# Deformable-sampling kernel: corner weights in PSUM, squares on ScalarE, 64-row score products, table groups ahead of the key arithmetic

### What does this kernel compute?

```python
def layer0(g):                      # attention over pixels
    value = l2norm_c(einsum('nchw,oc->nohw', g, W) + b).reshape(N, C, HW)
    f = l2norm_c(g).reshape(N, C, HW)
    att = clip(einsum('ncp,ncq->npq', f, f), 0.0) ** 2
    return einsum('ncq,npq->ncp', value, att)

def layer1(g):                      # deformable 3x3 convolution
    om = conv3x3(g, offset_w) + offset_b          # 18 offsets, 9 masks per pixel
    y0, x0 = floor(h_im), floor(w_im)             # per pixel and tap
    s = hh*hw*g[y0,x0] + hh*lw*g[y0,x0+1] + lh*hw*g[y0+1,x0] + lh*lw*g[y0+1,x0+1]
    return einsum('nckhw,ock->nohw', s * sigmoid(mask), dcn_w)

x = x + layer0(gn(x)); x = x + layer1(gn(x))
x = x + diagonal_lstm_both_ways(gn(x))
x = x + layer3(gn(x))               # as layer 1, offsets also stretched by a learned factor
```

### What was edited?

- `W4`, the corner weights, is no longer an SBUF tile for all chunks of a pair but one chunk's worth in PSUM bank 6. `positions` is cut into `place`, `split` and `index_rows`, called at k = 6, 8 and 10, and the four corner products move to a new `corner_weights` at k = 0 of the chunk that uses them.
- The fifth block of turned samples goes to bank 7 instead of 6; the value product of the preparation alternates between banks 5 and 4.
- All squares are ScalarE's; `square` on VectorE is gone.
- The keys of both images lie in plane 0 of `KEY`, and each score product runs over the 64 rows of its image. TensorE's loop over chunks is written out for the bodies with attention.
- `EARLY` is all 13 groups and `BESIDE` is empty.
- The drain is made in both sampled layers.

```diff
-        W4 = [sb(f"w4_{n}", [P, PREPS * CT, 4]) for n in range(NB)]
+        W4 = PS[:, 6, 0:4 * CT].rearrange("p (r q) -> p r q", q=4)
...
-        EARLY = range(6)
-        BESIDE = [range(6, 8), range(8, 10), range(10, 12), range(12, TJ // 2), (), (), ()]
+        EARLY = range(TJ // 2)
+        BESIDE = [()] * NCH
...
-                        if att:
-                            pool.memset(DRAIN[:, :], 0.0).then_inc(pool_drained, 1)
-                            wait_apart(pool, pool_drained, c * TPC + t + 1)
+                        pool.memset(DRAIN[:, :], 0.0).then_inc(pool_drained, 1)
+                        wait_apart(pool, pool_drained, c * TPC + t + 1)
...
-                    mm = pe.matmul(PS[0:keys(k), 2 * (k % S_BUFS) + a, 0:CH], KEY[:, a, k * P:k * P + keys(k)],
-                                   KEY[:, a, bass.ds(j * CH, CH)], start=True, stop=True)
+                    r = slice(a * C, (a + 1) * C)
+                    mm = pe.matmul(PS[0:keys(k), 2 * (k % S_BUFS) + a, 0:CH], KEY[r, 0, k * P:k * P + keys(k)],
+                                   KEY[r, 0, j * CH:(j + 1) * CH], start=True, stop=True)
...
-                if k in ACT_SQ:
-                    wait_apart(pe, weights_act, c * len(ACT_SQ) + ACT_SQ.index(k) + 1)
-                else:
-                    wait_apart(pe, weights_dve, c * len(DVE_SQ) + DVE_SQ.index(k) + 1)
+                wait_apart(pe, squared, c * QT + k + 1)
...
-                    mm = pe.transpose(PS[0:n, 5 + s // 4, (s % 4) * P:(s % 4 + 1) * P],
+                    mm = pe.transpose(PS[0:n, 5 + 2 * (s // 4), (s % 4) * P:(s % 4 + 1) * P],
...
-                with pe.Fori(0, NCH) as j:
-                    if i is None:
+                if i is None:
+                    with pe.Fori(0, NCH) as j:
                         sampling_chunk(m, b, q, None, j, False)
-                    else:
+                else:
+                    for j in range(NCH):
                         scores(i * NCH + j, j, 0)
...
-                if k in ACT_SQ:
-                    act.wait_ge(relu_done, c * QT + k + 2)
-                    act.activation(AW[0:n, k % A_BUFS], AW[0:n, k % A_BUFS], ACT.Square).then_inc(weights_act, 1)
+                act.wait_ge(relu_done, c * QT + k + 2)
+                act.activation(AW[0:n, k % A_BUFS], AW[0:n, k % A_BUFS], ACT.Square).then_inc(squared, 1)
...
-                did(v.tensor_tensor(WL[:, :, :], LO[:, 1], MS[:, :, :], ALU.mult))
-                did(v.tensor_tensor(WH[:, :, :], HI[:, 1], MS[:, :, :], ALU.mult))
+                v.tensor_tensor(WL[:, :, :], LO[:, 1], MS[:, :, :], ALU.mult)
+                v.tensor_tensor(WH[:, :, :], HI[:, 1], MS[:, :, :], ALU.mult).then_inc(coords_ready, 1)
...
+            def corner_weights(c, q):
+
+                v.wait_ge(coords_ready, q + 2)
+                flat = "p t k -> p (t k)"
                 for n, (yw, xw) in enumerate(((LO, WL), (HI, WL), (LO, WH), (HI, WH))):
-                    ins = v.tensor_tensor(W4[b][:, rows, n], yw[:, 0].rearrange(flat), xw[:, :, :].rearrange(flat), ALU.mult)
-                ins.then_inc(coords_ready, 1)
-                assert own.n == OWN, (own.n, OWN)
+                    ins = v.tensor_tensor(W4[:, :, n], yw[:, 0].rearrange(flat), xw[:, :, :].rearrange(flat), ALU.mult)
+                ins.then_inc(corners_ready, 1)
+                v.wait_ge(corners_ready, c + 1)
...
-                        v.tensor_tensor(KEY[r, a, px], G[r, px], RLEN[r, 0, :], ALU.mult)
+                        v.tensor_tensor(KEY[r, 0, px], G[r, px], RLEN[r, 0, :], ALU.mult)
...
-            def square(c, k):
-                v.wait_ge(relu_done, c * QT + k + 2)
-                w = AW[0:keys(k), k % A_BUFS]
-                v.tensor_tensor(w, w, w, ALU.mult).then_inc(weights_dve, 1)
...
-                            if k == 6 and not last:
-                                positions(q + j, j + 1, b)
-                            elif k == 6 and nxt:
-                                positions(q + j, 0, nxt[1])
+                            if k == 0:
+                                corner_weights(c, q + j - 1)
+                            to = (j + 1, b) if not last else (0, nxt[1]) if nxt else None
+                            if to and k == 6:
+                                own = Count(q + j, OWN)
+                                place(q + j, to[0], own)
+                            if to and k == 8:
+                                split(own)
+                            if to and k == 10:
+                                index_rows(*to, own)
```

More of the change, by code:

```diff
@@ L783, in normalize_for_sampling, with own_step, place @@
                                 ALU.subtract, ALU.mult).then_inc(g_ready, 1)
-            def positions(q, jj, b):
-                own = Count(q, OWN)
-                rows = slice(0, CT) if isinstance(jj, int) else bass.ds(jj * CT, CT)
+            def own_step(own, ins):
+                ins.then_inc(own_dve, 1)
+                v.wait_ge(own_dve, own())
+            def place(q, jj, own):
                 tiles = slice(0, TPC) if isinstance(jj, int) else bass.ds(jj * TPC, TPC)
-                def did(ins):
-                    ins.then_inc(own_dve, 1)
-                    v.wait_ge(own_dve, own())
+                did = lambda ins: own_step(own, ins)
                 v.wait_ge(omT_ready, q + 1)
@@ L826, in positions, with split @@
                 did(v.tensor_scalar(POS[:, :], POS[:, :], 0.0, float(PW - 1), ALU.max, ALU.min))
+            def split(own):
+                did = lambda ins: own_step(own, ins)
                 did(v.tensor_copy(FI[:, :], POS[:, :]))
@@ L834, in positions, with index_rows @@
                 did(v.tensor_scalar(LO[:, :], HI[:, :], -1.0, 1.0, ALU.mult, ALU.add))
+            def index_rows(jj, b, own):
+                rows = slice(0, CT) if isinstance(jj, int) else bass.ds(jj * CT, CT)
                 flat = "p t k -> p (t k)"
-                did(v.scalar_tensor_tensor(out=IX[:, :], in0=FF[:, 0].rearrange(flat), scalar=float(PW),
-                                           in1=FF[:, 1].rearrange(flat), op0=ALU.mult, op1=ALU.add))
-                v.tensor_tensor(IU[b][:, rows], IX[:, :], K.image_row[:, :], ALU.add).then_inc(own_dve, 1)
-                own()
-                did(v.tensor_tensor(WL[:, :, :], LO[:, 1], MS[:, :, :], ALU.mult))
-                did(v.tensor_tensor(WH[:, :, :], HI[:, 1], MS[:, :, :], ALU.mult))
+                own_step(own, v.scalar_tensor_tensor(out=IX[:, :], in0=FF[:, 0].rearrange(flat), scalar=float(PW),
+                                                     in1=FF[:, 1].rearrange(flat), op0=ALU.mult, op1=ALU.add))
+                v.tensor_tensor(IU[b][:, rows], IX[:, :], K.image_row[:, :], ALU.add)
+                v.tensor_tensor(WL[:, :, :], LO[:, 1], MS[:, :, :], ALU.mult)
+                v.tensor_tensor(WH[:, :, :], HI[:, 1], MS[:, :, :], ALU.mult).then_inc(coords_ready, 1)
+                assert own.n == OWN, (own.n, OWN)
+            def positions(q, jj, b):
+                own = Count(q, OWN)
+                place(q, jj, own)
+                split(own)
+                index_rows(jj, b, own)
+            def corner_weights(c, q):
+                v.wait_ge(coords_ready, q + 2)
+                flat = "p t k -> p (t k)"
                 for n, (yw, xw) in enumerate(((LO, WL), (HI, WL), (LO, WH), (HI, WH))):
-                    ins = v.tensor_tensor(W4[b][:, rows, n], yw[:, 0].rearrange(flat), xw[:, :, :].rearrange(flat), ALU.mult)
-                ins.then_inc(coords_ready, 1)
-                assert own.n == OWN, (own.n, OWN)
+                    ins = v.tensor_tensor(W4[:, :, n], yw[:, 0].rearrange(flat), xw[:, :, :].rearrange(flat), ALU.mult)
+                ins.then_inc(corners_ready, 1)
+                v.wait_ge(corners_ready, c + 1)
             def normalize_for_attention(i):
@@ L938, in chunk @@
                 def chunk(j, last):
-                    for k in range(QT if i is not None else 3 * TPC):
-                        if m is not None and k < 3 * TPC:
+                    for k in range(3 * TPC):
+                        if m is not None:
                             c, t = m * NCH + j, k // 3
@@ L943, in chunk @@
                                 skew_pair(j)
[L944 to L947 removed]
+                            if k == 0:
[5 more added lines that the diff above has]
+                            if to and k == 8:
+                                split(own)
+                            if to and k == 10:
+                                index_rows(*to, own)
                             if k % 3 == 0:
[L949 removed]
+                                weigh_corners(c, t)
                             elif k % 3 == 1:
@@ L953, in chunk @@
                                 add_rows(c, t)
-                        if i is not None and k in DVE_SQ:
-                            square(i * NCH + j, k)
                     if i is not None:
```

24 lines of the change are left out of this document (9 added, 15 removed).

### What does the profiler show before the change?

How to read it: one execution, slowest core, us unless ns; L and a number is a source line. 1 busy time by engine, 2 the same in 40 slices (tenths; PEclk the granted TensorE clock), 3 DMA queues, 4 the chain that set the end, 5 groups by cost and what they waited for, 6 DMA issues and landing times. The chain is left out here.

```text
span 14489.8 us, 110898 instructions
## 1 busy us (share of the span) xinstructions
PE 8644.1 (60%) x26294; PEld 3625.3 (25%) x26294; DVE 6885.5 (48%) x8889; ACT 4883.7 (34%) x7671; POOL 8632.6 (60%) x7465
## 2 busy tenths in 40 slices
PE   7888887878788787852188888233332323333322
PEld 2333333323233333321044444111111111111111
DVE  3444545454544545444344444444454454444444
ACT  4444443434344444431178888111111111111100
POOL 0176775757576675767500000477777777777777
PEclk9899898989899898975599999555555555555555
DMA  0122222222222222227522222634343443433332
GB/s 7 37 84 78 87 82 82 82 81 82 81 82 81 83 84 80 85 84 175 139 56 56 58 56 56 127 98 115 97 114 101 114 114 99 115 98 98 97 94 88
DMA packets 1168915, 1277.68 MB, mean 88 GB/s; under 512 B 795967, under 2 KB 924415, under 8 KB 1164671
## 3 DMA queue, kind: packets, MB, share of 16 engines
q0 software_dynamic: 338688, 925.30, 21.6%
q1 hardware_dynamic: 815710, 347.84, 10.5%
q10 hardware_dynamic: 14368, 3.21, 0.1%
HBM read 1080.00 MB, written 195.82 MB: 88 GB/s over the span
## 5 line engine op out<-in xcount | busy, mean ns | idle before, releaser
L423 POOL DMA_INDIRECT b_gathered<-table,b_iu x3528 | 4451.0, 1262 | 1323.9 <-issue 988.5
L423 POOL DMA_INDIRECT d_gathered<-table,d_iu x3528 | 4114.3, 1166 | 1279.1 <-issue 1049.6
L518 PE MATMUL PS<-b_key 128*128 (+1 forms) x5600 | 2557.9, 583 | 18.2 <-ACT b_weights L694 7.3
L543 PE MATMUL PS<-ident,d_sample 128*128 128x128 f32 (+1 forms) x1960 | 504.2, 421 | 3229.5 <-DVE d_sample L893 2996.5
L694 ACT ACTIVATE b_weights<-PS 128x896 f32<-128x896 f32 (+1 forms) x1400 | 1281.8, 916 | 2296.3 <-PE PS L518 1886.3
L531 PE MATMUL PS<-b_weights,b_values 128*64 128x448 f32 (+1 forms) x5600 | 1466.7, 591 | 619.0 <-DVE b_weights L873 585.0
L881 DVE TENSOR_TENSOR d_gathered<-d_gathered,d_w 128x2304 f32<-128x2304 f32 x392 | 1002.6, 2558 | 1494.8 <-DMA d_gathered<-table,d_iu 1451.8
L881 DVE TENSOR_TENSOR b_gathered<-b_gathered,b_w 128x2304 f32<-128x2304 f32 x392 | 1002.2, 2557 | 1395.2 <-DMA b_gathered<-table,b_iu 1391.5
L704 ACT ACTIVATE d_sampleT<-PS 128x512 f32<-128x512 f32 x392 | 233.2, 595 | 3346.0 <-PE PS L543 2676.3
L518 PEld LDWEIGHTS PS<-b_key 128*128 128x128 f32 (+1 forms) x5600 | 994.5, 197 | 1330.5 <-issue 1325.1
L873 DVE TENSOR_TENSOR b_weights<-b_weights 128x896 f32<-128x896 f32 x672 | 731.2, 1088 | 1185.2 <-ACT b_weights L694 943.3
(11 more groups left out here) (224 smaller groups left out, 9533.6 us busy)
## 6 DMA issues: line engine op xcount, KB each, us to landing
b_gathered<-table,b_iu POOLq DMA_INDIRECT x3528
d_gathered<-table,d_iu POOLq DMA_INDIRECT x3528
l_x_and_h<-xs SPq DMA_DIRECT2D x224, 224.0 KB, 3.6
hs<-l_hT SPq DMA_DIRECT2D x224, 224.0 KB, 2.4
d_h<-hs SPq DMA_DIRECT2D x32, 1554.0 KB
table<-b_table_rows SPq DMA_DIRECT2D x208, 128.0 KB, 1.9
table<-d_table_rows SPq DMA_DIRECT2D x208, 128.0 KB
xs<-b_key SPq DMA_DIRECT2D x14, 1568.0 KB
```

The lines of the kernel that those rows point to most:

```text
L423: pool.indirect_dma_start(GB[:, g, k, :], None, tables[b], bass.IndirectOffsetOnAxis(ap=ix, axis=0)).then_inc(gathered[g], 16)
L518: mm = pe.matmul(PS[0:keys(k), 2 * (k % S_BUFS) + a, 0:CH], KEY[:, a, k * P:k * P + keys(k)], KEY[:, a, bass.ds(j * CH, CH)], start=True, ...
L543: mm = pe.transpose(PS[0:n, 5 + s // 4, (s % 4) * P:(s % 4 + 1) * P], S[:, t % 2, s * P:s * P + n], K.ident[:, :])
```

### What were the times without the change?

| | us |
|---|---|
| timed runs, median of 3 | 14365.74 (14364.51 to 14372.98) |
| the profiled execution | 14491.91 (span 14489.8) |
| TensorE busy in the span | 8644.1 (60%) |
| VectorE busy | 6885.5 (48%) |
| ScalarE busy | 4883.7 (34%) |
| GpSimd busy | 8632.6 (60%) |

### Did it help?

Run time went down by 7.1%.

The changed kernel takes **13350.69 us**, median of 3 runs (13342.79 to 13350.76), against 14365.74: a ratio of 0.929, 95% interval 0.9269 to 0.9311. Its profiled execution took 13350.69 us too (span 13348.9). The forecast of 13430 is 79 us, or 0.6%, too high; the measured time is inside its range.

The account below looks back on a forecast made before the run. GpSimd's gathers, held by VectorE instructions with two SBUF operands, set the pace except in pair 0's attention. Gains of 703 + 57 + 60 + 114 = 934 us from 14365.7 gave about 13430 us, range 13150 to 13850.

Parts of the forecast that it names:

- pair 0: Attention alone, before any sampling: score products on 64 rows were to win 7 x 16.3 = 114 us.
- seven combined images: Attention beside the previous pair's sampling: shorter tiles and quicker image starts, 100.5 us each, 703 us together.
- pair 7: Last pair's sampling alone, with skewing: 14.57 us a tile becomes 13.5, plus 4 us, 57 us won.
- second layer: Second sampled layer: 13.04 us a tile becomes 12.9, 60 us won after the drain's 282 us cost.
- Part 1: Corner weights in PSUM: the corner product holds no gather; the column sum then costs about 0.89 us a tile.
- Part 2: Drain in the second layer: 0.72 us more for each of 392 tiles, 282 us lost, all on the path.
- Part 5: All 13 table groups first: gathers start earlier, but tile 4 comes only 1.5 us sooner, not 19.
- Part 4: Score products on 64 rows: 0.90 us a step instead of 1.70; ScalarE then limits attention alone, 48.5 us a chunk.
- Part 3: All squares on ScalarE: 672 leave VectorE, with 165 us of gather stalls; ScalarE is busy 59 of 90 us a chunk.
- Rival 1: Corner product still holds gathers despite PSUM: 13.9 us a tile, 228 us won, 14140 us; chance 0.12.
- Rival 2: Score products run one after the other: nothing won in attention alone, 157 us lost beside sampling, 13700 us; chance 0.12.
- Rival 3: TensorE's clock stays at 1.2 GHz in combined images, decisive under about 0.67 mean clock: 15340 us; chance 0.04.

Follow-up runs that it names:

- r_before: The kernel before, unchanged, profiled and timed once more: 14364.4 us, ratio 0.9999; its profiled span is 14362.6 us.
- e_w4_sbuf: The changed kernel with its corner weights (one chunk's) back in SBUF, all else kept: 14445.7 us, ratio 1.0053 against the kernel before.
- e_early6: The changed kernel with 6 table groups ahead of the key arithmetic and 7 beside it, as before: 13325.2 us, ratio 0.9276.
- e_psum_alone: The kernel before with corner weights in PSUM, corner products at chunk start and TensorE's chunk loop written out: 13224.3 us, ratio 0.9207.

### Why was the prediction right, step by step?

| term | forecast us | measured us |
|---|---|---|
| pair 0 | 114 | 128 |
| seven combined images | 703 | 683 |
| pair 7 | 57 | 87 |
| skew and LSTM | 0 | -4 |
| second layer | 60 | 120 |
| sum | 934 | 1014 |

The measured column compares the span of `r_before`, 14362.6, with 13348.9. Seven images stand for 7 x 97.6, from the mean of six; pair 0 is what is then left up to the end of the seventh. Three terms came out above their forecast, by 104 us together, and two below, by 24; so the sum was 80 us too low. Within the combined images two errors cancel, as shown below.

**Part 1** was right in mechanism and nearly in size. A corner product in PSUM holds no gather; the column sum is what meets the train, 1.06 us in the case shown above, and with the row sum 0.83 a tile in the second layer (366 gathers lose 293 us at the one and 63 lose 33 at the other, over 392 tiles), where 0.89 was taken. `e_w4_sbuf` fixes its worth at 1095 us, more than the whole change brought. A sentence of the Trainium skill, page "SBUF — State Buffer", section "Who interferes with whom", holds here: a VectorE instruction with at most one SBUF input does not contend outside the 2-port modes, one with two does. The same section says that tensor_scalar can enter those modes, and of 30 gathers begun inside a tensor_scalar of 128 x 896 from SBUF (L868) 20 were held, against none of 140 inside a reciprocal of that size; which mode was on, no run shows. The page's remark that tensor_tensor did not stall DMA does not hold for these gathers, by the rows above.

**Part 2.** The pause is 0.69 us where 0.72 was taken, but the run without it gains 336 / 392 = 0.86 a tile. The prediction let pause and stall add; they don't, because the pause sets where the train meets the column sum (0.80 us lost to it with the pause, 0.58 without).

**The second layer** is the mis-sized term: 120 for 60. A steady tile went from 13.06 to 12.76, not from 13.04 to 12.9. The 0.15 was a small difference of three large numbers (the corner product's 1.7 won, 0.89 and 0.72 lost), and each was rounded to the bad side: losses of the gathers 0.83 for 0.89, pause 0.69 for 0.72, 12.87 made into 12.9, and 0.02 at the tile of before. That is 0.14 on 392 tiles, 55 of the missing 60. The same shows in pair 7, 87 for 57: its tiles went from 14.61 to 12.95 and not to 13.5, and its start gave 13 us where 4 were taken.

**Combined images**: 97.6 for 100.5 each. Counted as the prediction did, over 45 tiles from tile 4 on, the tile is 12.73 where 12.9 was forecast; but it had been 14.79, and 14.99 only in the long execution. So 2.06 were won where 2.09 was forecast: that this agrees is luck, two errors of 0.17 and 0.20 that cancel. The other 5 us are at the start of an image, where tile 4 comes at +146 for +151 (means of six).

**Part 5** held as argued, and the rows under "How many groups first" show it: a GpSimd that starts 24 us sooner stands 24 us in front of tile 4, which waits for the key arithmetic. The gain was put at 1.5 us for an image; by `e_early6` it is a loss of 3. The 1.5 was no price of the groups: it set the 13.8 us by which tile 0's buffer comes later against a row sum without squares before it, and the squares are off VectorE with 6 groups too.

**Part 4** held in its main step: 0.96 us for a score step where 0.90 to 1.70 were the bounds and 0.90 was taken. A chunk of attention alone takes 46.9 us for 64.8, where 48.5 was forecast. The 48.5 had ScalarE as the limit, and this was wrong: relu and square overlap by 0.09, so that ScalarE needs 1.79 us a key step against TensorE's 1.86, and with half the squares gone from ScalarE the chunk still takes 47.0. So all squares on ScalarE were free in pair 0, but not by the argument given. The Trainium skill's rule, page "TensorEngine Tiling (Array Packing)", section "Key Properties", that a change of tiling mode drains the engine, cost at most those 0.06 us a step here if 0.90 is the least that a score step can take; no run has it alone.

**Part 3** held: no cost of the squares on ScalarE is seen, and off VectorE they no longer hold gathers, which the forecast had inside its 2.8 us a tile. With the other parts in place they are worth 213 us, in `e_psum_alone` by its images 98.

**The rivals.** Rival 1 is refuted by 1528 gathers inside corner products, none of them long, and by `e_w4_sbuf` its price was 300 us too low. The counts given against it were too low too, with the same verdict: in the trace of before 73 gathers begin inside an L911 or L916 and none is long, 28 inside an L867 and all are. Rival 2 is refuted by the 0.96; and its second half was wrong as well, since 128-row products cost the combined images 2 us and not 22: the key step fits under GpSimd's 90 us a chunk. Rival 3 didn't come: 0.87 in the images against a threshold of 0.67.

Open: what the written-out loop on TensorE costs or gives, which no run has by itself, and why the squares cost 32 us an image with 13 groups first (12 at tile 4, 20 in the later tiles) and 14 in `e_psum_alone` (6 and 8).

### What carries over to other kernels?

When a train of gathers on GpSimd sets the pace, look at each VectorE instruction that overlaps it and put one of its operands in PSUM if it has two in SBUF; a wide product with a small broadcast operand is the cheapest to move. Then undo each part of a combined change on its own: here one part was worth 1095 us, two gave 140 and 213, and two took 336 and 25. They need not add up: the squares were worth 213 us in one surrounding and about 98 in another. An engine that starts sooner gains only up to the buffers it may fill, so find what frees the first of them before you hurry its start.

### What did the hardware show unexpectedly?

A wait between gathers costs more than its length when a VectorE instruction follows the train in step: the pause of 0.69 us cost 0.86 a tile in the second layer and 0.81 in the first, and the SBUF corner product cost 1.91 us with a drain in front and 1.67 without. VectorE read the broadcast PSUM operand as fast as the SBUF one, 2554 against 2559 ns for 2304 columns. A reciprocal of 128 x 896 takes 5.75 us, and none of the 140 gathers that began inside one in the kernel after was long (median 0.95 us). Two profiled executions of one kernel differed by 127 us (14491.9 and 14364.6), while all its timed runs lay within 20.
